# A fused decoder layer: another table of projections, late values, and a norm taken tile by tile

## The diff under test

- The table has its own form for the first and the last group. `V2` of the first group moves from the prologue into its first step, which leaves 3 steps without projection. In the last group the 7 such steps are spread among the projections, with three together at the end.
- Values follow the transposes by four tiles (`LAG`) and not by two; `pt` has four buffers and not two, `osum` four and not two.
- The copies that double K (`double_k`) are issued ahead of the store of the last self-attention output.
- `x2` of the first feed-forward batch is loaded earlier and normalised within the last group; the last two groups of matmuls of `O0` and `O1` are put behind the first three chunks of both.
- The norm's chain has 9 linked steps and not 11, with fewer waits among them. The last feed-forward batch is normalised tile by tile; elsewhere the expert's product is made and added before the shared one.

```diff
-    SLOTS = ["V3", "K2", "O0", "Q2", "O1", "O2", "K3", "Q3", "O3", "V0+", "K0+", "Q0+", "V1+", "V2+", "K1+", "Q1+"]
...
+    PROLOGUE = [("V", 0, 0), ("K", 0, 0), ("Q", 0, 0), ("V", 0, 1), ("K", 0, 1), ("Q", 0, 1)]
+    NEXT = ["V0+", "K0+", "Q0+", "V1+", "V2+", "K1+", "Q1+"]
+    MIDDLE = ["V3", "K2", "Q2", "O0", "O1", "O2", "K3", "Q3", "O3"] + NEXT
+    FIRST = ["V2", "V3", "K2", "", "Q2", "", "K3", "Q3", ""]
+    NEXT_TO_FIRST = NEXT
+    LAST = ["V3", "K2", "", "O0", "Q2", "", "O1", "K3", "Q3", "", "O2", "", "O3", "", "", ""]
...
+        load_pair(wk, wkparts, 1, wk_loaded)
+        double_k(0, 0)
+        sp.wait_ge(proj_mm, made("Q", 0, 0))
+        load_pair(wq, wqparts, 1, wq_loaded)
         before.store_y(NB - 1)
-        double_k(-1, "K0+")
...
     def pt_hi_tile(g, t):
         act.wait_ge(t_mm, TILES * g + t + 1)
-        wait(act, av_mm, TILES * g + t - 1)
-        nc.scalar.copy(pt[:, t % 2, HI, :], tpsum[:, t % 2, :]).then_inc(pt_hi, 1)
+        wait(act, av_mm, TILES * g + t + 1 - LAG)
...
+        nc.scalar.copy(pt[:, t % LAG, HI, :], tpsum[:, t % 2, :]).then_inc(pt_hi, 1)
...
+    def values_before(g, t):
+
+        if t >= LAG:
+            values(g, t - LAG)
+        elif g:
+            values(g - 1, TILES + t - LAG)
+
+    def tensor_group(g):
         for step in range(STEPS):
-            name, tiles = slot(step, first, last), ahead(g, step, last)
-            if name:
+            item, tiles = SCHEDULE[g][step], ahead(g, step)
+            if item is None:
+                for e in range(2):
+                    if tiles:
+                        scores(*tiles[e])
+                    values_before(g, 2 * step + e)
+                    turn(g, 2 * step + e)
+            else:
                 for tile in tiles:
                     scores(*tile)
...
+                project(item)
+                for e in range(2):
+                    values_before(g, 2 * step + e)
+                for e in range(2):
+                    turn(g, 2 * step + e)
...
+        for item in EPILOGUE[:2]:
+            project(item, range(K - 1))
+        for item in EPILOGUE[:2]:
+            project(item, [K - 1])
...
+                    if not more:
+                        route_weights(b)
                         for i in range(T):
+                            add_expert(b, u, i)
+                            add_shared(b, u, i)
+                            one = slice(i, i + 1)
...
+                            norm3.variance(nc, b + i, one, T * b + i + 1)
+                            norm3.inverse(nc, b + i, one)
+                            norm3.scale(nc, z[:, u], z[:, u], [i])
+                        return
```

More of the change, by code:

```diff
@@ L77, in stats, with variance @@
         nc.vector.bn_stats(self.stat[:, i, :], y[:, i, :]).then_inc(self.have_stat, 1)
[L79 to L89, removed]
+    def variance(self, nc, b, tiles=slice(None), have=None):
+        v, st, n = nc.vector, self.stat[:, tiles, :], self.STEPS * b
+        mean, t, u = self.mean[:, tiles], self.t[:, tiles], self.u[:, tiles]
+        v.wait_ge(self.have_stat, self.T * b + self.T if have is None else have)
+        v.tensor_tensor(t, st[:, :, 1], st[:, :, 4], ALU.subtract).then_inc(self.step, 1)
+        v.scalar_tensor_tensor(out=u, in0=st[:, :, 2], scalar=self.D * EPS, in1=st[:, :, 5], op0=ALU.add,
+                               op1=ALU.add).then_inc(self.step, 1)
+        v.wait_ge(self.step, n + 2)
+        v.scalar_tensor_tensor(out=t, in0=t, scalar=0.25, in1=t, op0=ALU.mult, op1=ALU.mult).then_inc(self.step, 1)
+        v.wait_ge(self.step, n + 3)
+        v.scalar_tensor_tensor(out=self.var[:, tiles], in0=u, scalar=1.0 / self.D, in1=t, op0=ALU.mult,
@@ L90, in variance, with root @@
                                op1=ALU.add).then_inc(self.have_var, 1)
-    def root(self, nc, b):
+        v.tensor_tensor(mean, st[:, :, 1], st[:, :, 4], ALU.add).then_inc(self.step, 1)
+        v.wait_ge(self.step, n + 4)
+        v.tensor_scalar(mean, mean, 0.5, None, ALU.mult).then_inc(self.step, 1)
+    def root(self, nc, b, tiles=slice(None)):
         nc.scalar.wait_ge(self.have_var, b + 1)
-        nc.scalar.activation(self.std[:, :], self.var[:, :], ACT.Sqrt).then_inc(self.have_std, 1)
@@ L96, in inverse @@
-    def inverse(self, nc, b):
-        v, n = nc.vector, [self.STEPS * b + self.VARIANCE_STEPS]
+        nc.scalar.activation(self.std[:, tiles], self.var[:, tiles], ACT.Sqrt).then_inc(self.have_std, 1)
+    def inverse(self, nc, b, tiles=slice(None)):
+        v, n = nc.vector, self.STEPS * b + self.VARIANCE_STEPS
+        r, t = self.r[:, tiles], self.t[:, tiles]
         v.wait_ge(self.have_std, b + 1)
[L100 to L105, removed]
+        v.reciprocal(r, self.std[:, tiles]).then_inc(self.step, 1)
+        v.wait_ge(self.step, n + 1)
+        v.scalar_tensor_tensor(out=t, in0=r, scalar=-0.5, in1=r, op0=ALU.mult, op1=ALU.mult).then_inc(self.step, 1)
+        v.wait_ge(self.step, n + 2)
+        v.tensor_tensor(t, t, self.var[:, tiles], ALU.mult).then_inc(self.step, 1)
+        v.wait_ge(self.step, n + 3)
+        v.scalar_tensor_tensor(out=r, in0=t, scalar=1.5, in1=r, op0=ALU.add, op1=ALU.mult).then_inc(self.step, 1)
+        v.wait_ge(self.step, n + 4)
@@ L113, in scale_on_pool, with scale @@
                                     ALU.mult).then_inc(self.normed, 1)
-    def scale(self, nc, out, y):
+    def scale(self, nc, out, y, tiles=None):
         v = nc.vector
-        for i in range(self.T):
+        for i in range(self.T) if tiles is None else tiles:
             v.tensor_scalar(out[:, i, :], y[:, i, :], self.mean[:, i:i + 1], self.r[:, i:i + 1], ALU.subtract,
@@ L733, in pieces @@
[L733 to L760, removed]
-        h, t = divmod(2 * step + LEAD, TILES)
[L763 to L772, removed]
+    PROLOGUE = [("V", 0, 0), ("K", 0, 0), ("Q", 0, 0), ("V", 0, 1), ("K", 0, 1), ("Q", 0, 1)]
@@ new lines, in cross_attention @@
+    SCHEDULE = [[item_of(g, name) for name in
+                 (FIRST + NEXT_TO_FIRST if g == 0 else LAST if g == GROUPS - 1 else MIDDLE)] for g in range(GROUPS)]
+    EPILOGUE = [("O", GROUPS - 1, j) for j in range(T)]
+    ORDER = PROLOGUE + [item for steps in SCHEDULE for item in steps if item] + EPILOGUE
+    NUMBER = {item: n for n, item in enumerate(ORDER)}
+    assert all(len(steps) == STEPS for steps in SCHEDULE) and len(NUMBER) == len(ORDER) == 16 * GROUPS
+    MADE, SPLIT, counts = {}, {}, [0, 0]
@@ new lines, in cross_attention, with made, split, ahead @@
+    for item in ORDER:
+        if item[0] != "O":
+            counts = [counts[0] + 1, counts[1] + (1 if item[0] == "V" else 2)]
+            MADE[item], SPLIT[item] = counts
+    def made(*item):
+        return MADE[item]
+    def split(item, head=1):
+        return SPLIT[item] - (1 - head if item[0] != "V" else 0)
+    def ahead(g, step):
+        h, t = divmod(2 * step + LEAD, TILES)
+        return [] if g + h == GROUPS else [(g + h, t), (g + h, t + 1)]
+    def hole(g, step):
+        return step >= 0 and SCHEDULE[g][step] is None
@@ L774, in cross_attention, with item_before, head_done @@
+    def item_before(g, step):
+        return SCHEDULE[g][step - 1] if step else SCHEDULE[g - 1][-1] if g else PROLOGUE[-1]
+    def head_done(g, step):
+        if step % 2 == 0:
+            return None
+        n = (step - 3) // 2
+        return (g, n) if n >= 0 else (g - 1, HH - 1) if g else None
     sp, pool, act, dve, pe = nc.sync, nc.gpsimd, nc.scalar, nc.vector, nc.tensor
     WV, cp, xp = held.third, held.first, held.second
-    WO, ks = sc.sb("WO", [P, 2, PAIRS, D], F32R), sc.sb("ks", [P, 2, 2, 2, S], F32R)
@@ L795, in cross_attention, with bank_of @@
          "passed"))
-    k_doubled = [sc.sem(f"k_doubled{n}") for n in range(2)]
+    k_doubled = [[sc.sem(f"k_doubled{e}{r}") for r in range(2)] for e in range(2)]
     wv_loaded, c_loaded, x_loaded, bias_ready = held.wv_loaded, held.c_loaded, held.x_loaded, held.bias_ready
-    WS_AT = [STEPS - 5 + k for k in range(K)]
+    def bank_of(item):
+        return projp[:, NUMBER[item] % 2, :]
     def sides(e):
@@ L889, in sync_group @@
             sp.sem_inc(wv_ready, 1)
-        if not (opens and h == 0):
+        if g:
             store_y(g - 1)
@@ L896, in sync_group @@
         if not last:
[L897 to L902, removed]
+            for j in (0, 1):
+                sp.wait_ge(proj_mm, made("K", g + 1, j))
+                load_pair(wk, wkparts, nh * PAIRS + j + 1, wk_loaded)
+                double_k(g + 1, j)
+                sp.wait_ge(proj_mm, made("Q", g + 1, j))
+                load_pair(wq, wqparts, nh * PAIRS + j + 1, wq_loaded)
+        if g == GROUPS - 2:
+            load_x2(0)
         if opens:
@@ L928, in norm_tile, with split_out, pool_group @@
                                 ALU.mult, ALU.mult).then_inc(p_ready, 1)
-    def split_hi(g, j):
+    def split_out(g, j):
         pool.wait_ge(o_sum, HH * g + 2 * j + 2)
         if j == 0:
+            if g == 0:
```

(312 more changed lines are left out.)

345 lines of the change are left out of this document (145 added, 200 removed).

## The program it belongs to

```python
x = layernorm(x + self_attention(x, W))                    # one head, triangular mask
q, k, v = x @ Wq + bq, ctx @ Wk + bk, ctx @ Wv + bv        # 16 heads of 64
att = softmax(einsum('bhqd,bhkd->bhqk', q * scale, k))
x = layernorm(x + einsum('bhqk,bhkd->bhqd', att, v) @ Wo + bo)
scores = softmax(x @ W_gate)                               # 7 experts, the best 2 set a weight
x = layernorm(x + x @ W_shared.T + weight * (x @ W_expert.T) + bias)
```

## Where the time went without the edit

| | us |
|---|---|
| Device time, median of 3 (2013.05 to 2018.53) | 2017.41 |
| Profiled execution, its own time | 2012.89 |
| Its span | 2011.2 |
| TensorE busy (97% of the span) | 1958.3 |
| VectorE / ScalarE / GpSimd busy | 1484.3 / 1163.0 / 713.5 |
| TensorE's wait for `c_op` ahead of the last output projections | 1.6 |

### Profiler output for the unedited kernel

How to read it: one execution, slowest core, us unless ns; L and a number is a source line. 1 busy time by engine, 2 the same in 40 slices (tenths; PEclk the granted TensorE clock), 3 DMA queues, 4 the chain that set the end, 5 groups by cost and what they waited for, 6 DMA issues and landing times. The chain is left out here.

```text
span 2011.2 us, 29627 instructions
## 1 busy us (share of the span) xinstructions
PE 1958.3 (97%) x9856; PEld 1639.6 (82%) x9856; DVE 1484.3 (74%) x3162; ACT 1163.0 (58%) x2467; POOL 713.5 (35%) x839
## 2 busy tenths in 40 slices
PE   8999999799999999999999999999999999889997
PEld 7888888578888888888888888888888888667786
DVE  5767676577777777777777777777777777778886
ACT  5455544566666666666666666666666666622221
POOL 2222432132333333233333324333332333346763
PEclk9999999999999999999999999999999999989999
DMA  5778778552543525354452744535264453122121
GB/s 209 282 280 296 292 274 343 194 189 88 196 149 124 193 69 195 109 168 168 150 197 63 241 126 158 167 106 188 73 201 134 140 191 124 53 90 69 61 81 63
DMA packets 111223, 326.49 MB, mean 162 GB/s; under 512 B 9056, under 2 KB 9056, under 8 KB 107104
## 3 DMA queue, kind: packets, MB, share of 16 engines
q1 hardware_dynamic: 111072, 324.59, 47.6%
HBM read 207.12 MB, written 83.89 MB: 145 GB/s over the span
## 5 line engine op out<-in xcount | busy, mean ns | idle before, releaser
L927 POOL TENSOR_SCALAR c_prob<-c_prob,all_rden 128x512 f32<-128x512 f32 x512 | 348.6, 693 | 950.4 <-DVE all_rden L1076 950.3
L978 ACT ACTIVATE c_prob<-a_score,all_negmax 128x512 f32<-128x512 f32 x512 | 348.1, 685 | 400.4 <-DVE all_negmax L1070 400.4
L1111 DVE TENSOR_TENSOR c_pt<-a_turned,c_pt 128x512 fp32r<-128x512 f32 x512 | 330.9, 687 | 179.9 <-ACT c_pt L1005 176.0
L1070 DVE TENSOR_REDUCE all_negmax<-a_score 128x1 f32<-128x512 f32 x512 | 328.5, 681 | 6.3 <-PE a_score L1246 6.1
L1246 PE MATMUL a_score<-c_ks,c_qs 128*128 128x512 f32 x1024 | 305.3, 418 | 11.5 <-DMA c_ks<-c_ks 6.4
L1005 ACT CAST c_pt<-a_turned 128x512 fp32r<-128x512 f32 x512 | 274.8, 587 | 36.3 <-PE a_turned L1257 32.8
L1270 PE MATMUL a_av<-c_pt,c_vs 128*128 128x512 f32 x1024 | 280.0, 393 | 13.3 <-DVE c_pt L1111 13.3
L1257 PEld LDWEIGHTS a_turned<-all_ident,c_prob 128*128 128x128 f32 x2048 | 241.1, 141 | 37.1 <-POOL c_prob L927 1.3
L1257 PE MATMUL a_turned<-all_ident,c_prob 128*128 128x128 f32 x2048 | 269.6, 274 | 0.6 <-POOL c_prob L927 0.5
L1270 PEld LDWEIGHTS a_av<-c_pt,c_vs 128*128 128x128 f32 x1024 | 192.0, 189 | 56.9 <-issue 8.7
L1246 PEld LDWEIGHTS a_score<-c_ks,c_qs 128*128 128x128 f32 x1024 | 174.2, 191 | 34.7 <-issue 7.4
(11 more groups left out here) (170 smaller groups left out, 2769.9 us busy)
## 6 DMA issues: line engine op xcount, KB each, us to landing
all_first_buffer<-ctxT_scratch SPq DMA_DIRECT2D x64, 512.0 KB, 7.1
c_wk<-wk_scratch SPq DMA_DIRECT2D x64, 512.0 KB, 3.9
c_wq<-wq_scratch SPq DMA_DIRECT2D x64, 512.0 KB, 4.8
all_second_buffer<-x1T_scratch SPq DMA_DIRECT2D x16, 2048.0 KB, 11.8
c_ks<-c_ks SPq DMA_DIRECT2D x128, 256.0 KB, 3.3
ctxT_scratch<-s_csp SPq DMA_DIRECT2D x8, 2048.0 KB, 7.4
c_y<-y_steps_scratch SPq DMA_DIRECT2D x16, 1024.0 KB, 5.6
y_steps_scratch<-c_y SPq DMA_DIRECT2D x15, 1024.0 KB, 6.2
```

Source lines behind the costliest of these rows:

```text
L927: nc.gpsimd.tensor_scalar(prob[:, n % 2, i, :], prob[:, n % 2, i, :], rden[:, n % 2, i:i + 1], 1.0, ALU.mult, ALU.mult).then_inc(p_ready, 1)
L978: nc.scalar.activation(prob[:, n % 2, i, :], spsum[:, i % 2, :], ACT.Exp, bias=negmax[:, n % 2, i:i + 1], scale=1.0, accum_out=den[:, n % ...
L1070: nc.vector.tensor_reduce(negmax[:, n % 2, i:i + 1], spsum[:, i % 2, :], AX.X, ALU.max, negate=True).then_inc(smax, 1)
L1111: nc.vector.tensor_tensor(pt[:, t % 2, LO, :], tpsum[:, t % 2, :], as_f32(pt[:, t % 2, HI, :]), ALU.subtract).then_inc(pt_lo, 1)
```

## On the chip

About level: a run takes 0.22% less time than it did.

The changed kernel takes 2010.13 us (median of 11 runs, 2008.56 to 2011.55); the kernel before, over the 11 runs that it has by now, 2013.26 us (2012.59 to 2018.53). The ratio is 0.9978 with a 95% interval of 0.9969 to 0.9987: 0.2% faster, where 1.1% had been forecast. The profiled spans are 2008.4 and 2011.2 us.

A forecast was written before the change was run, and what follows sets the result against it. TensorE was taken to bound the kernel, alone in the full steps, with gains only from idle time at the edges. Terms 5 + 9 + 2.5 + 1.6 + 2.5 + 2 = 22.6 us took 2017.4 to 1995 us, range 1985 to 2006.

The forecast's parts named there:

- four tiles of lag and spread-out holes should give back 9: Steps without a projection: of 18 us of waits (values for low parts 13.3, scores for the exponential 5.1), 9 come back.
- The rival in the forecast: Full steps: new VectorE and ScalarE order makes TensorE wait 0.25 us each, adding 28 us (2023 us); chance of slower 0.03.
- The clock: Stretches at the low clock, which follow idle time: some should go, giving 2 us.
- The doubled K: Single 6.4 us wait behind a store in the DMA order: issuing the copy first gives 5 us back.
- the split of shared and expert products: Feed-forward products' 4.2 us wait for their bank: splitting shared from expert gives 2.5 us.
- the end: Last 11 us: shorter scales, the expert's addition ahead of the last product and a shorter norm chain give 2.5 us.
- The output projection's wait: Output projection: its 1.6 us wait goes, since two banks of ready chunks stand ahead of it.
- the sum: Whole kernel: the terms 5 + 9 + 2.5 + 1.6 + 2.5 + 2 give 22.6 us.

## Afterwards

### Why the prediction missed

The forecast was 1995 us, 22.6 us below before; the gain by the spans is 2.8 us. The main cause of the measured outcome: the seven steps without projection that were spread through the last group of cross-attention. That group took 97.7 us, and 80.7 us when these steps alone were put back in one row at its end, which brought the kernel to 1994.1 us. Against the kernel before, the group lost 14.6 us of the 17.4 us that the start up to it (5.8 us), the output projections behind it (0.6 us) and the feed-forward stage (11.0 us) had gained.

- **The failed step: "four tiles of lag and spread-out holes should give back 9" of the 18 us of waits in steps without projection.** In the last group they cost 14.6 us against before. I took a step without projection as a place where a latency is exposed, and reasoned that alone between full steps it would be covered by its neighbours. It isn't. A full step leaves work to ScalarE and VectorE (1.38 and 1.53 us for a projected Q, both heads). If the next step has a projection too, its 2.88 us of matmuls hide that work. If the next step is a short one, the work falls into it, ahead of the maximum on which the next scores depend. In a row that happens once (one wait of the scores for the exponential in the last group, 1.8 us), spread it happens at each (eight waits, 8.7 us). Putting VectorE's maximum of the scores ahead of the finishing of the last projection gave 5.6 us of the group back by itself, computing the first feed-forward norm behind the group and not within it 7.6 us by itself, both together 12.0 of the 17.0; the other 5.0 us are not traced to a cause. The lag of four tiles was not what failed: with the steps in a row it shortened the group by some 2 to 3 us, though the whole kernel showed no difference clear of noise.
- **The norm moved into the group** I had not costed at all. With the steps in a row and the norm at the same step numbers, all of them full steps there, the kernel took 1994.1 us, so its work is hidden where steps are full. With the steps spread it fell on the lone short steps between full ones. It also bought nothing: behind the group the kernel took 236.2 us with it and 235.7 us without. The rival in the forecast, work on VectorE that stretches steps, named the right mechanism, but for the full steps, which did not change (TensorE busy for 400 of 400 us from 500 to 900 us). Its 112 full steps are 117 by the table (128 less 11), which changes nothing here.
- **The clock** was to give 2 us. In the last group it took: TensorE was busy 80.7 us with the steps spread and 73.4 with them in a row, for the same matmul records, and idle 9.6 us longer. About 1.1 us of the longer busy time are the modelled ends of matmuls ahead of seven more gaps (0.16 us each, as 12 matmuls show 2.88 us and the next start comes after 2.72), so some 6.2 of the 17.0 us are slower matmuls, an estimate. The mean granted clock was 0.90 and 0.96. The granted clock has two levels, 1.2 and 2.4 GHz, and a projection right behind a stall took 4.45 us, with a mean granted clock of 0.62, where one in a full stretch took 2.88 us at 1.00. The Trainium skill, in "TensorE: Matmul & The Clock Gate", section "HAM oscillation — how this bites in real kernels", tells of a loop whose waits for DMA bring every next piece of matmuls back to the slow clock. This trace agrees behind three of the four lone steps; its waits are shorter and are for ScalarE and VectorE.
- **The doubled K** was to give 5 us by being issued ahead of a store. The wait of 6.4 us is gone, and the last group starts 4.9 us earlier in comparable work. The size fits, but no run has this edit alone: in the same stretch the first group also lost one of its short steps, and its own waits did not fall. Those of scores and of values or transposes were 9.4 us there, and are 10.6 us.
- **The feed-forward stage** was sized at 2.5 us for the split of shared and expert products and 2.5 us for the end. Direction right, size off by two: with this stage's change alone in the kernel before, the gain was 11.0 us. From transpose to transpose a batch went from 27.1 to 25.9 us, over six batches 7.3 us, where the rows of waits had shown 0.7 us per batch. By the starts of the matmuls in the batch that starts at 1834 us in the kernel before, the place of that wait lost 1.0 us (0.87 us ahead of the product that waited and 0.12 us in it), and another 0.2 us lay behind the first transposes, where no wait is shown. The end gave 3.8 us.
- **The output projection's wait** of 1.6 us was to go, and shrank to 0.4 us.
- **The base.** The kernel before stood at 2017.4 us by three runs when I forecast and at 2013.3 by eleven; by the ratio the measured gain is 4 us, so this explains none of the miss in the gain, but my 1995 us stood on a base that was high. That the kernel with the steps in a row reaches 1994 us does not bear the sum out: the feed-forward stage gave 11.0 us where 5 were forecast, and the last group became 2.4 us shorter, with 9 us forecast for it and the short steps of the first group together.

### What to carry to other kernels

Before spreading light steps (here those without a projection) among heavy ones, add up what each other engine carries over from a heavy step: a light step hides little of it, so lay light steps together (80.7 against 97.7 us for the same work here), or put the operation that frees the scarce bank (here the maximum, with two score banks) first on its engine. An off-path job such as a norm is free only in steps whose bound engine has slack to cover it; look at which steps those are, not at the engine's mean load (VectorE was busy 73% of the span and still stopped TensorE). A stall in a kernel bound by TensorE can cost nearly twice what the idle time shows, by the slower matmuls behind it (17.0 us here, of which idle time was 9.6 us). And check that a job moved forward is needed early: the norm's move gained nothing behind the group.

### What was not expected of the hardware

In the last group of the changed kernel, behind lone steps without projection whose longest waits were 1.6, 3.0 and 2.1 us, TensorE's next 12 matmuls took 4.5, 4.5 and 3.8 us in place of 2.9. Before that group it had been busy without a gap for over a thousand microseconds. It did not happen behind every stall: in the same kernel the projection behind waits of 0.7 and 0.4 us took 2.90 us, with VectorE's maximum put first one behind a wait of 1.43 us took 2.89 us, and with the norm taken out of the group one behind a wait of 1.77 us took 2.90 us. With both edits, two projections each behind a longest wait of 1.49 us took 4.51 and 2.91 us, so the length of the last wait alone does not tell.
